# Both layers of a block-diagonal network as native float32 matmuls instead of three split products

**Profile.** One profiled execution on the slowest core, in us unless ns is written; L12 is line 12 of the kernel. 1 busy time (PEld: TensorE's weight loads), 2 busy tenths in 40 slices (PEclk: granted clock), 3 DMA queues, 4 the chain that ended last, 5 costly groups with the idle time before them and its releaser, 6 DMA issues.

```text
span 539.1 us, 8064 instructions; the slowest of 8 cores (530.4 to 539.1 us)
## 1 busy us (share of the span) xinstructions
PE 485.7 (90%) x3064; PEld 431.1 (80%) x3064; DVE 334.7 (62%) x642; ACT 209.8 (39%) x392; POOL 142.8 (26%) x125
## 2 busy tenths in 40 slices
PE   3999999969999799999836777799999999999997
PEld 3999999769997699988735445688888888888885
DVE  0223677625778375785629947477777777777772
ACT  1224578416686346773608721111221111221110
POOL 2102131112222032220314003233344433334440
PEclk9999999989999999999968989899999999999999
DMA  7995368994357893439940167987777777777113
GB/s 211 325 321 178 106 176 235 198 255 125 132 185 189 220 204 113 141 80 224 291 149 0 41 136 184 304 286 246 246 235 235 235 234 235 236 244 223 78 79 156
DMA packets 53941, 103.65 MB, mean 192 GB/s; under 512 B 2320, under 2 KB 37136, under 8 KB 45968
## 3 DMA queue, kind: packets, MB, share of 16 engines
q1 hardware_dynamic: 53456, 102.08, 65.1%
q0 software_dynamic: 448, 1.06, 0.8%
HBM read 69.58 MB, written 33.55 MB: 191 GB/s over the span
## 4 chain that ended last, share of the span: by engine, by line
PE 76%; DMA 12%; DVE 6%; SPq 3%; ACT 2%; issue 1%; ACTq 0%
PE ps L389 20%; PE ps L367 10%; PE ps L366 10%; PE ps L365 10%; DMA spill<-E_lo 8%; PE ps L359 5%; PE ps L449 4%; PE ps L399 4%; PE ps L401 4%; PE ps L413 3%; DMA et<-spill 2%; SPq L267 2%; PE ps L414 2%; PE ps L415 2%; DVE E_lo L619 2%; ACT E_hi L540 2%
## 5 line engine op out<-in xcount | busy, mean ns | idle before, releaser
L389 PE MATMUL ps<-cst,xbuf 128*128 128x96 f32 x1024 | 122.9, 277 | 10.3 <-DMA xbuf<-xw 9.1
L389 PEld LDWEIGHTS ps<-cst,xbuf 128*128 128x128 f32 x1024 | 120.9, 194 | 12.7 <-issue 10.6
L365 PE MATMUL ps<-u_hi,fuse_hi 128*128 128x512 f32 x256 | 101.3, 396 | 1.4 <-POOL u_lo L711 0.8
L367 PE MATMUL ps<-u_hi,fuse_lo 128*128 128x512 f32 x256 | 101.1, 395 | 0.0
L366 PE MATMUL ps<-u_lo,fuse_hi 128*128 128x512 f32 x256 | 101.1, 395 | 0.0
L698 POOL TENSOR_TENSOR z_lo<-modes,z_hi 128x704 fp32r<-128x704 f32 x24 | 40.3, 1681 | 174.8 <-DVE z_hi L588 174.8
L711 POOL TENSOR_TENSOR u_lo<-fuse_raw,u_hi 128x512 fp32r<-128x512 f32 x32 | 41.9, 1311 | 82.9 <-ACT u_hi L485 70.6
L399 PE MATMUL ps<-cst,Bw 128*128 128x128 f32 x264 | 53.4, 285 | 7.5 <-DVE E_lo L619 7.5
L711 POOL TENSOR_TENSOR u_lo<-modes,u_hi 128x512 fp32r<-128x512 f32 x32 | 41.3, 1291 | 67.2 <-ACT u_hi L485 52.9
L359 PEld LDWEIGHTS ps<-g_parts,et 128*128 128x128 f32 x256 | 39.4, 192 | 23.3 <-issue 12.9
L359 PE MATMUL ps<-g_parts,et 128*128 128x256 f32 x256 | 41.7, 287 | 17.7 <-DMA et<-spill 17.7
(11 more groups left out here) (63 smaller groups left out, 671.3 us busy)
## 6 DMA issues: line engine op xcount, KB each, us to landing
xbuf<-xw SPq DMA_DIRECT2D x31, 1024.0 KB, 7.3
xbuf<-xp SPq DMA_DIRECT2D x16, 1024.0 KB, 9.5
et<-spill SPq DMA_DIRECT2D x14, 1024.0 KB, 7.5
out<-ot_even SPq DMA_DIRECT2D x8, 1024.0 KB, 7.2
spill<-E_hi SPq DMA_DIRECT2D x14, 512.0 KB, 8.6
spill<-E_lo SPq DMA_DIRECT2D x14, 512.0 KB, 8.3
out<-modes SPq DMA_DIRECT2D x7, 1024.0 KB, 7.1
et<-spill SPq DMA_DIRECT2D x2, 768.0 KB, 7.0
```

Source lines behind the costliest of these rows:

```text
L365: mm(mix_out(o), w_hi, u_hi[m % 2][:, k, :], start=(k == 0), stop=False)
L367: return mm(mix_out(o), w_lo, u_hi[m % 2][:, k, :], start=False, stop=(k == CB - 1))
L389: last = mm(bank(n, i // 4)[:, (i % 4) * SN:(i % 4 + 1) * SN], xc[:, q % XB, c0 + i, :], f_w, start=True, stop=True)
```

**Starting point.**

| what | value |
|---|---|
| time, median of 3 runs | 547.1 us (540.5 to 590.91) |
| the profiled execution: its time | 540.86 us |
| the profiled execution: its span, on the slowest core | 539.1 us |
| TensorE matmul busy (PE) | 485.7 us, 90% of the span |
| TensorE weight load busy (PEld, overlaps PE) | 431.1 us, 80% |
| VectorE busy (DVE) | 334.7 us, 62% |
| ScalarE busy (ACT) | 209.8 us, 39% |
| GpSimd busy (POOL) | 142.8 us, 26% |
| chain that ended last | PE 76%, DMA 12%, DVE 6%, SPq 3%, ACT 2% |

**Task.**

```python
Z = jnp.fft.rfft2(x, axes=(-2, -1), norm='ortho')
...
hr, hi = _complex_linear(Zr, Zi, w1_real, w1_imag, b1_real, b1_imag)
hr = jax.nn.gelu(hr, approximate=False)
hi = jax.nn.gelu(hi, approximate=False)
yr, yi = _complex_linear(hr, hi, w2_real, w2_imag, b2_real, b2_imag)
yr = _softshrink(yr, LAM)
yi = _softshrink(yi, LAM)
...
y = jnp.fft.irfft2(Zr_out + 1j * Zi_out, s=(h, w), axes=(-2, -1), norm='ortho')
y = jnp.einsum('oc,bchw->bohw', fuse_w, y)
return x + y
```

**Modification.** Layer 1 reads the modes and layer 2 reads the hidden values directly, with the float32 weights, one native matmul for each output. The splits of modes, hidden values and weights go, with their buffers and semaphores; the weights and signs are kept in two buffers by turns, and a list entry "z" (which split the modes) goes from the order of jobs. The jobs of TensorE keep their order.

```diff
@@ order of jobs
-MLP_ORDER = (("s2", 0), ("z", 0), ("s2", 1), ("z", 1), ("l1", 0), ("s2", 2), ("z", 2), ("l1", 1), ("l2", 0), ("s2", 3), ("z", 3),
-             ("l1", 2), ("s2", 4), ("z", 4), ("l2", 1), ("l1", 3), ("z", 5), ("l2", 2), ("l1", 4), ("l2", 3), ("l1", 5),
+MLP_ORDER = (("s2", 0), ("s2", 1), ("l1", 0), ("s2", 2), ("l1", 1), ("l2", 0), ("s2", 3),
+             ("l1", 2), ("s2", 4), ("l2", 1), ("l1", 3), ("l2", 2), ("l1", 4), ("l2", 3), ("l1", 5),
              ("t", 0), ("t", 1), ("l2", 4), ("l2", 5))
...
@@ buffers
-        mlp_w = sb("mlp_w", [P, 4, P])
-        mlp_hi = sb("mlp_hi", [P, 4, P], fp32r)
-        mlp_lo = sb("mlp_lo", [P, 4, P], fp32r)
+        mlp_w = sb("mlp_w", [P, 2, 4, P])
...
@@ TensorE
                 elif stage in ("l1", "l2"):
-                    wait_for({})
-                    layer, x_hi, x_lo, hi_ready, lo_ready = ((0, z_hi, z_lo, zhi_ready, zlo_ready) if stage == "l1" else
-                                                             (2, hid_hi, hid_lo, hhi_ready, hlo_ready))
+                    if stage == "l1":
+                        layer, src = 0, modes[:, :, j * LN:(j + 1) * LN]
+                        wait_for(taken("s2", ((j + 1) * LN - 1) // KH // 8, cb))
+                    else:
+                        layer, src = 2, hid[:, j % 2, :, :]
+                        wait_for(taken("l1", j, cb))
                     if j == 0:
-                        pe.wait_ge(wlo_ready, cb + 1)
-                    pe.wait_ge(hi_ready, cb * L_JOBS + j + 1)
-                    pe.wait_ge(lo_ready, cb * L_JOBS + j + 1)
+                        pe.wait_ge(wneg_ready, cb + 1)
                     for i in range(2):
-                        o, w_hi, w_lo = bank(n, i)[:, 0:LN], mlp_hi[:, layer + i, :], mlp_lo[:, layer + i, :]
-                        mm(o, w_hi, x_hi[:, j % 2, i, :], start=True, stop=False)
-                        mm(o, w_hi, x_lo[:, j % 2, i, :], start=False, stop=False)
-                        last = mm(o, w_lo, x_hi[:, j % 2, i, :], start=False, stop=True)
+                        last = mm(bank(n, i)[:, 0:LN], mlp_w[:, cb % 2, layer + i, :], src[:, i, :], start=True, stop=True)
...
@@ ScalarE
                 elif stage == "l1":
-                    if j >= 2:
-                        act.wait_ge(hlo_ready, cb * L_JOBS + j - 1)
+                    if j == 0:
+                        act.wait_ge(b_in, (cb + 1) * 16)
                     copy(hid[:, j % 2, 0, :], bank(n, 0)[:, 0:LN], ACT.Gelu, bias=mlp_b[:, 0:1])
                     copy(hid[:, j % 2, 1, :], bank(n, 1)[:, 0:LN], ACT.Gelu, bias=mlp_b[:, 1:2]).then_inc(evac["h_act"], 1)
-                    act.wait_ge(evac["h_act"], cb * L_JOBS + j + 1)
-                    copy(hid_hi[:, j % 2, :, :], hid[:, j % 2, :, :], ACT.Copy).then_inc(hhi_ready, 1)
...
@@ VectorE
-            def raise_z(j, cb):
...
-                copy(z_hi[:, j % 2, :, :], modes[:, :, j * LN:(j + 1) * LN]).then_inc(zhi_ready, 1)
...
-                if stage == "l1":
-                    dve.wait_ge(hhi_ready, cb * L_JOBS + j + 1)
-                    nc.vector.tensor_tensor(hid_lo[:, j % 2, :, :], hid[:, j % 2, :, :], hid_hi[:, j % 2, :, :].bitcast(fp32),
-                                            ALU.subtract).then_inc(hlo_ready, 1)
...
@@ GpSimd
-                nc.gpsimd.tensor_copy(mlp_hi[:, :, :], mlp_w[:, :, :]).then_inc(whi_ready, 1)
-                pool.wait_ge(whi_ready, cb + 1)
-                nc.gpsimd.tensor_tensor(mlp_lo[:, :, :], mlp_w[:, :, :], mlp_hi[:, :, :].bitcast(fp32), ALU.subtract).then_inc(wlo_ready, 1)
...
-            def lower_z(j, cb):
-
-                pool.wait_ge(zhi_ready, cb * L_JOBS + j + 1)
-                nc.gpsimd.tensor_tensor(z_lo[:, j % 2, :, :], modes[:, :, j * LN:(j + 1) * LN], z_hi[:, j % 2, :, :].bitcast(fp32),
-                                        ALU.subtract).then_inc(zlo_ready, 1)
```

More of the change, by code:

```diff
@@ L105, in slots @@
     for n, (stage, _, _) in enumerate(JOBS):
[L106 to L109, removed]
         slot = free.pop(0)
@@ L120 @@
 SLOT, BEFORE, I2_SLOTS = slots()
-DONE = {job: n + 1 for n, job in enumerate(job for job in JOBS if job[0] != "z")}
+DONE = {job: n + 1 for n, job in enumerate(JOBS)}
 def spectral_mix(nc, xw, xp, mlp, bias, fuse_t, const, out, spill):
@@ L161, in spectral_mix @@
         modes_k = modes[:, :, :].rearrange("p g (m k) -> p g m k", k=KH)
-        hid_hi = sb("hid_hi", [P, 2, 2, LN], fp32r)
-        hid_lo = sb("hid_lo", [P, 2, 2, LN], fp32r)
         shrunk = sb("shrunk", [P, 2, 2, 2, LN])
@@ L166, in spectral_mix @@
             pass
-        z_hi = sb("z_hi", [P, 2, 2, LN], fp32r)
-        z_lo = sb("z_lo", [P, 2, 2, LN], fp32r)
+        sb("V_first", [P, KW * P - 4 * LN])
         hid = sb("hid", [P, 2, 2, LN])
@@ L217, in spectral_mix @@
         zeroed, w_in, b_in, wneg_ready = sem("zeroed"), sem("w_in"), sem("b_in"), sem("wneg_ready")
-        whi_ready, wlo_ready, negb_ready, shrink_b_ready = sem("whi_ready"), sem("wlo_ready"), sem("negb_ready"), sem("shrink_b_ready")
+        negb_ready, shrink_b_ready = sem("negb_ready"), sem("shrink_b_ready")
         x_first_in = sem("x_first_in")
@@ L225, in spectral_mix @@
         evac = {n: sem(n) for n in PER}
-        zhi_ready, zlo_ready, hhi_ready, hlo_ready = sem("zhi_ready"), sem("zlo_ready"), sem("hhi_ready"), sem("hlo_ready")
         pos_ready, d_ready = sem("pos_ready"), sem("d_ready")
@@ L453, in _ @@
             for n, job in enumerate(JOBS):
-                if job[0] != "z":
-                    forward_job(n, *job)
+                forward_job(n, *job)
             for slot in I2_SLOTS:
@@ L487, in forward_job @@
             def forward_job(n, stage, j, cb):
-                if stage in ("z", "mix"):
+                if stage == "mix":
                     return
@@ L582, in form_u @@
                 nc.vector.tensor_tensor(rows, i2_out(m, k)[:, :, 1, :], rows, ALU.add).then_inc(u_ready, 1)
-            def raise_z(j, cb):
-                dve.wait_ge(evac["z_act"], cb * S2_JOBS + ((j + 1) * LN - 1) // KH // 8 + 1)
-                dve.wait_ge(evac["z_dve"], cb * S2_JOBS + ((j + 1) * LN - 1) // KH // 8 + 1)
-                copy(z_hi[:, j % 2, :, :], modes[:, :, j * LN:(j + 1) * LN]).then_inc(zhi_ready, 1)
             def forward_job(n, stage, j, cb):
[L591 to L594, removed]
+                if stage in ("i0", "mix", "l1"):
                     return
@@ L597, in forward_job @@
                     form_u(*PIECES[j], ahead=True)
-                    return
-                if stage == "l1":
-                    dve.wait_ge(hhi_ready, cb * L_JOBS + j + 1)
-                    nc.vector.tensor_tensor(hid_lo[:, j % 2, :, :], hid[:, j % 2, :, :], hid_hi[:, j % 2, :, :].bitcast(fp32),
-                                            ALU.subtract).then_inc(hlo_ready, 1)
                     return
@@ L671, in load_mlp @@
             def load_mlp(cb):
-                if cb:
-                    pool.wait_ge(wlo_ready, cb)
-                pool.dma_start(mlp_w[:, :, :], mlp[cb, :, :, :]).then_inc(w_in, 16)
+                w = mlp_w[:, cb % 2, :, :]
+                if cb >= 2:
+                    pool.wait_ge(evac["y_act"], (cb - 1) * L_JOBS)
+                pool.dma_start(w, mlp[cb, :, :, :]).then_inc(w_in, 16)
                 pool.wait_ge(w_in, cb * 16 + 16)
                 if cb:
-                    pool.wait_ge(zlo_ready, cb * L_JOBS)
-                nc.gpsimd.tensor_tensor(mlp_w[64:128, :, 0:BS], zero[64:128, :, :], mlp_w[64:128, :, 0:BS],
+                    pool.wait_ge(shrink_b_ready, cb)
+                nc.gpsimd.tensor_tensor(w[64:128, :, 0:BS], zero[64:128, :, :], w[64:128, :, 0:BS],
                                         ALU.subtract).then_inc(wneg_ready, 1)
@@ L684, in load_mlp @@
                 pool.dma_start(mlp_b[:, :], bias[cb, :, :]).then_inc(b_in, 16)
+                pool.wait_ge(b_in, cb * 16 + 16)
                 pool.wait_ge(wneg_ready, cb + 1)
-                nc.gpsimd.tensor_copy(mlp_hi[:, :, :], mlp_w[:, :, :]).then_inc(whi_ready, 1)
-                pool.wait_ge(whi_ready, cb + 1)
-                nc.gpsimd.tensor_tensor(mlp_lo[:, :, :], mlp_w[:, :, :], mlp_hi[:, :, :].bitcast(fp32), ALU.subtract).then_inc(wlo_ready, 1)
-                pool.wait_ge(b_in, cb * 16 + 16)
                 nc.gpsimd.tensor_tensor(shrink_b[:, 1, :], zero[:, 0, 0:2], mlp_b[:, 2:4], ALU.subtract).then_inc(negb_ready, 1)
@@ L693, in load_mlp @@
                 nc.gpsimd.tensor_scalar(shrink_b[:, 1, :], shrink_b[:, 1, :], LAM, None, ALU.subtract).then_inc(shrink_b_ready, 1)
-            def lower_z(j, cb):
-                pool.wait_ge(zhi_ready, cb * L_JOBS + j + 1)
-                nc.gpsimd.tensor_tensor(z_lo[:, j % 2, :, :], modes[:, :, j * LN:(j + 1) * LN], z_hi[:, j % 2, :, :].bitcast(fp32),
-                                        ALU.subtract).then_inc(zlo_ready, 1)
             for cb in range(CB):
                 load_mlp(cb)
-                for j in range(L_JOBS):
```

(1 more changed line is left out.)

**After the run.** Slower: a run takes 1.1% more time than it did.

The changed kernel took 550.49 us (median of 10 runs, 548.79 to 592.22) against 545.26 us for the kernel before (10 runs, 540.5 to 590.91). The ratio is 1.0113, with a 95% interval of 1.0079 to 1.0148. The change made the kernel about 6 us slower: clear of noise, and within 2%. The profiled execution took 550.05 us, with a span of 548.3 us; that of the kernel before took 540.86 us, the low end of its runs, so the difference of these two executions (9 us) is larger than that of the medians.

A forecast was written before the change was run, and what follows sets the result against it. The prediction took TensorE to bound the first three channel blocks and VectorE the last: +8 us for native matmuls, −5 us for removed splits, +1 us given back, +4 us on 540.9, so 545 us, range 538 to 552 us.

The forecast's parts named there:

- TensorE bounds blocks 0 to 2, and 36 layer jobs add 0.21 to 0.24 us each, 8 us in all.: Blocks 0 to 2: TensorE busy 59.59 of 60 us; native outputs cost 0.60 us, not 0.48; path about 8 us longer.
- The last block gives back 5 us less 1, because VectorE bounds it.: Last block, 284 to 304 us: VectorE busy 19.31 of 20 us; splits gone save 5 us, longer native matmuls return 1.
- The first layer jobs, ahead of the wait for the reload: Last block: three of twelve layer jobs precede TensorE's 11.0 us wait for the first spill reload, which swallows their growth.
- Taking the splits away beside TensorE gives nothing in blocks 0 to 2.: Blocks 0 to 2: splits run beside the busy TensorE, so removing them gains nothing; only the matmuls' own rate counts.
- The strongest way to a slower end was that VectorE's relief would be swallowed.: Last block: reloads or ScalarE take over and native matmuls cost more than scaled: about 553 us; slower by over 2%, chance 0.09.
- The sum was put on 540.9 us: Whole kernel: +8 − 5 + 1 = +4 us added to 540.9 us, giving 545 us, practically no change.

**Why the prediction was right or wrong.**

The forecast was 545 us, no change that matters, as a sum of +8 us for slower native products in the first three channel blocks and −4 us net from the last block. The kernel took 550.49 us and became 1.13% slower. The main cause of the measured slowdown is a term that the sum did not have: the change lets GpSimd fetch the network's weights for blocks 2 and 3 at about 100 and 175 us, among the spills and x loads, instead of at 150 and 221 us. Undoing this alone in the changed kernel brought it, on one chip, from 1.54% to 0.38% slower than the kernel before, and its median from 545.69 to 538.59 us. Doing it alone in the kernel before cost 1.67% (1.06 to 2.28%).

- *TensorE bounds blocks 0 to 2, and 36 layer jobs add 0.21 to 0.24 us each, 8 us in all.* The price is right. A native job took 1.19 us where six split products took 0.96, and on the cores that hardly stalled the stretch over three blocks grew from 195.6 to 202.7 us, 7.1 us. That TensorE is the bound there is right only between two stalls. The window of 190 to 250 us, in which TensorE was busy 59.59 us, begins behind the second of two waits for the spill of E_lo, 7.5 us together on the slowest core of the kernel before.
- *The last block gives back 5 us less 1, because VectorE bounds it.* Right. VectorE's work from the first i2 to the last layer matmul fell from 19.87 to 12.71 us, and the stretch from 23.5 to 17.7 us. The change made in the last block alone took 3.9 us off the kernel (a ratio of 0.9928). The first layer jobs, ahead of the wait for the reload, cost nothing that showed.
- *Taking the splits away beside TensorE gives nothing in blocks 0 to 2.* This step failed: it put the cost of everything but the products at nothing, and the runs showed about 7 us. The splits' arithmetic indeed gave nothing, but the splits' work on GpSimd was also what held the next fetch back: `load_mlp` stood behind `lower_z` in GpSimd's program. With it gone and with two weight buffers, the fetch ran ahead to the time of the spills and x loads. The stalls there, which the kernel before already had, became longer in the two profiled executions: the spill near 175 us took 15.03 us to land, not 13.38, and TensorE waited 4.57 us for the buffer, not 2.91. Behind such a wait TensorE often ran at the half clock for a while, 0.43 us for what takes 0.22.
- *The strongest way to a slower end was that VectorE's relief would be swallowed.* It was not; the slowdown came by another way, an earlier transfer. The diff has it in `load_mlp`, whose wait before the fetch changed, and the prediction did not look at it.
- *The sum was put on 540.9 us*, the profiled execution. That one was a low draw: the median of three stood at 547.1 us beside it, and the median of ten is 545.26 us. So the time of 545 us that was forecast is no slowdown at all against the kernel before, though the sum said +4 us. The difference measured is +6 us (1.13% of 545).

Without the moved fetch the forecast's sum, +4 us or 0.7%, lies inside what was measured for that kernel, 1.0038 with an interval of 0.9998 to 1.0077, near its upper end. An earlier run of it on another chip gave 1.0102 (1.0026 to 1.0179), which holds it too and tells less.

What stays open: why 256 KB weigh so much. At the 231 GB/s that the core's DMA engines moved from 184 to 196 us in the changed kernel they are 1.1 us each (262,144 bytes over 231 GB/s), and the two stalls on the slowest core were 1.4 us longer in sum with the moved fetch, when both kernels ran on one chip. Most of the rest fits the fallen clock, about 5 us by the windows around the stalls of that core, an estimate. That is one execution of each kernel; what makes the clock fall behind one stall and not behind another is not shown. Whether it matters that GpSimd and not SyncE issues the fetch was not tried. The long stalls came to neighbouring cores together: with the fetch moved alone, waits of 7.3 to 7.5 us for E_lo in front of s2 on cores 0, 1, 6 and 7 and 0.4 to 3.6 us on the others. The Trainium skill ("HBM Reference", Specifications (TRN2)) has pairs of cores share the bandwidth of their memory, which could make a core's burst its neighbour's stall; no run here tries that.

**What to carry to other kernels.**

Work that is off the critical path can still be the brake that places a transfer. When a diff takes such work away, or gives a buffer a second copy, list every transfer that the same engine issues behind it, and ask at what time each will now start and what it will meet there. If it meets a burst, a wait on an event of the right time puts it elsewhere; here two lines of it were worth 7 us.

Three float32r products in place of one native float32 product cost TensorE less time (0.48 against 0.60 us at 352 columns), so dropping the split pays only where the engines that make the parts are the bound, as in the last block, and not where TensorE is. The change in the last block alone, with the fetches where they were, was the one variant here that was faster than the kernel before (0.9928).

**What the runs showed of the hardware that was not expected.**

Moving three fetches of 256 KB, 0.8 of the 103.65 MB that a core transfers, changed the time by 1.67% with nothing else altered but a second buffer for them. And stalls of similar length differed in what followed. After a stall of 1.99 us, the only one on that core between 105 and 130 us, the granted clock was 0.93 in that window (kernel before, core 0); after one of 3.50 us it stayed at 1.00 (the last block changed alone, core 6). Cores of one execution differed by up to 20 us in span (524.6 to 544.4 us with the fetch moved alone) for the same program; the four longest, 540.4 to 544.4 us, were the four that had waited 7.3 us or more for E_lo.
